# Two selective-scan layers with experts: first sums, sequence stores, planes and projection of the scan phase rearranged

### What does this kernel compute?

```python
def layer_conv(x):                       # x: 4 x 256 x 24 x 24
    seq = concat([token, pixel_shuffle(ln_c(x))])     # 4 x 2305 x 64
    u, z = split(seq @ in_proj.T);  u = silu(causal_conv4(u) + conv_b)
    dt, Bm, Cm = split(u @ x_proj.T);  dt = softplus(dt @ dt_proj.T + dt_b)
    h = exp(dt * A) * h + (dt * u) * Bm               # scan over 2305 steps
    y = (sum_n(h * Cm) + u * D) * silu(z)
    return pixel_unshuffle((y @ out_proj.T)[1:])      # 64 -> 256 channels
x = x + layer_conv0(x);  t = tokens(x);  t = t + moe0(ln_t(t))   # top 2 of 8, and a shared expert
x = x + layer_conv1(x);  t = tokens(x);  t = t + moe1(ln_t(t))   # top 1 of 8 with capacity
```

### What does the change do?

The planes of batches 0 to 2 are copied during the last chunk; those of batch 3 after the last gate. `wout` is read twice over, so that each matmul of the projection has 128 columns, of which the first 64 are used. Work for chunks past the last is left out, with the zero rows that they read. The second row buffer of the experts is no longer filled with zeros in the tail; the expert phase stores T there, and the second layer's front writes the sum of the two row buffers to T with GpSimd alone. In the front the sums of dt for chunk 0 come after group 5 instead of 6 in the first layer and after the last group in the second; `load_xs` waits for fewer tiles; the sequence of batches 2 and 3 is stored inside chunks 0 and 1.

```diff
+AT_PLANES = (3, 4, 6, 8, 10, 12)
...
-            pool.tensor_tensor(rows[:, t, :], rows[:, t, :], more[t // GT][:, t % GT, :], ALU.add).then_inc(summed, 1)
+            pool.tensor_tensor(T[:, t, :], rows[:, t, :], more[t // GT][:, t % GT, :], ALU.add).then_inc(ready, 1)
...
-        if l == 0:
-            dve.wait_ge(summed, t + 1)
-            ins = nc.vector.tensor_tensor(T[:, t, :], T[:, t, :], rows[:, t, :], ALU.add)
...
-        AT_W, AT_U0, AT_DT0, AT_U1, AT_DT1, AT_STEP0, AT_DTU0 = ((7, 11, 14, 18, 22, 6, 19), (99, 11, 14, 18, 22, 6, 23))[l]
+        AT_W, AT_U0, AT_DT0, AT_U1, AT_DT1, AT_STEP0, AT_DTU0 = ((7, 11, 14, 18, 22, 5, 19), (99, 11, 14, 18, 22, 8, 99))[l]
...
-            sp.wait_ge(placed, 2 * 4)
+            sp.wait_ge(placed, 2 * 3)
             sp.wait_ge(front_mm, mm_at(0, "z"))
             load_xs(1)
...
             replicate_bc(0)
+            store_dt(0)
             store_seq(1, 0)
-            store_dt(0)
-            for c in range(1, 3):
-                store_seq(1, c)
+            store_seq(1, 1)
             replicate_dt(0)
-            sp.wait_ge(placed, 2 * 5)
+            sp.wait_ge(placed, 2 * 4)
             sp.wait_ge(front_mm, mm_at(1, "z"))
             load_xs(2)
-            for c in range(3, CPB):
+            for c in range(2, CPB):
                 store_seq(1, c)
-            for c in range(CPB):
-                store_seq(2, c)
             store_bc(1)
-            for c in range(CPB):
-                store_seq(3, c)
             store_dt(1)
-            for b in range(B):
-                sp.wait_ge(seq_stored[b], 16 * (CPB if b else CPB - 3))
...
+                if k + 2 < B:
+                    for c in range(CPB):
+                        store_seq(k + 2, c)
...
-                for part in range(2):
-                    own = slice(JUNK + part * B * HW // 2, JUNK + (part + 1) * B * HW // 2)
-                    sp.dma_start(g["to"][1][own, :].rearrange("(p r) c -> p (r c)", p=P),
-                                 zeros[:, 0:B * HW // 2 // P * C]).then_inc(rows_stored, 16)
...
-                prep_dt(k + 2)
-                prep_bc(k + 2)
+                if k + 2 < NCH:
+                    prep_dt(k + 2)
+                    prep_bc(k + 2)
...
-                out = front[0:TT, t % 2, 0:C].rearrange("p (c q) -> p q c", q=R * R)
+                out = front[0:TT, t % 2, :].rearrange("p (q c) -> p q c", q=R * R)
+                twice = m["wout"][:, :].unsqueeze(1).broadcast_to([P, 2, DM])
                 for q in range(R * R):
-                    mm = nc.tensor.matmul(out[:, q, :], yp[:, b % 2, q, j * TT:(j + 1) * TT], m["wout"][:, :],
+                    mm = nc.tensor.matmul(out[:, q, :], yp[b][:, q, j * TT:(j + 1) * TT], twice,
                                           start=True, stop=True, skip_group_check=True)
...
+            def unshuffle(b, i):
+                act.wait_ge(y_ready, START + CPB * (b + 1))
+                src, dst = planes(b, i)
+                nc.scalar.activation(dst, src, ACT.Copy).then_inc(unshuffled, 1)
...
-            for b in range(B):
-                act.wait_ge(y_ready, START + NCH)
-                if b >= 2:
-                    act.wait_ge(projected, START + TPB * (b - 1))
-                for i in range(R):
-                    src, dst = planes(b, i)
-                    nc.scalar.activation(dst, src, ACT.Copy).then_inc(unshuffled, 1)
+                        if k == NCH - 1 and i in AT_PLANES:
+                            if i == AT_PLANES[0]:
+                                act.wait_ge(dbu_ready, START + ITEMS * k)
+                                act.wait_ge(hc_ready, START + ND * k)
+                                act.wait_ge(hcp_ready, START + NP_ * k)
+                            unshuffle(*divmod(AT_PLANES.index(i), R))
+            for i in range(R):
+                unshuffle(B - 1, i)
...
-                    nc.vector.tensor_tensor(T[:, s, :], T[:, s, :], front[0:TT, s % 2, 0:C], ALU.add).then_inc(added, 1)
+                    nc.vector.tensor_tensor(T[:, s, :].rearrange("p (c q) -> p c q", q=R * R), T[:, s, :].rearrange("p (c q) -> p c q", q=R * R),
+                                            front[0:TT, s % 2, :].rearrange("p (q c) -> p c q", q=R * R)[:, 0:DM, :], ALU.add).then_inc(added, 1)
...
+            def keep(k):
+                own = g["to"][1][bass.ds(k * (GT * TT) + JUNK, GT * TT), :]
+                sp.dma_start(own.rearrange("(n p) c -> p n c", p=TT), T[:, bass.ds(k * GT, GT), :]).then_inc(kept, 16)
```

More of the change, by code:

```diff
@@ L229, in expert_tiles @@
     T, LOADS = g["T"], NT // GT
-    fetched, ready, summed = [sem(f"fetched{k}") for k in range(LOADS)], sem("ready"), sem("summed")
+    fetched, ready = [sem(f"fetched{k}") for k in range(LOADS)], sem("ready")
     FROM = 2 if l == 0 else 1
@@ L251, in vector @@
     def vector(dve, t):
-        if l == 0:
-            dve.wait_ge(summed, t + 1)
-            ins = nc.vector.tensor_tensor(T[:, t, :], T[:, t, :], rows[:, t, :], ALU.add)
-        else:
+        if l == 1:
             dve.wait_ge(fetched[t // GT], 16)
-            ins = nc.vector.scalar_tensor_tensor(out=T[:, t, :], in0=rows[:, t, :], scalar=g["share"][:, t:t + 1],
-                                                 in1=T[:, t, :], op0=ALU.mult, op1=ALU.add)
-        ins.then_inc(ready, 1)
+            nc.vector.scalar_tensor_tensor(out=T[:, t, :], in0=rows[:, t, :], scalar=g["share"][:, t:t + 1],
+                                           in1=T[:, t, :], op0=ALU.mult, op1=ALU.add).then_inc(ready, 1)
     def nothing(*_):
@@ L287, in phase_mamba @@
         y = sb("y", [P, (NCH + 1) * TC])
-        yp = rep[:, REP_ROWS:2 * REP_ROWS, :].rearrange("p r n -> p (r n)")[:, 0:2 * R * R * HW].rearrange(
-            "p (b q n) -> p b q n", b=2, q=R * R)
+        free, used_last = (rep[:, i * REP_ROWS:(i + 1) * REP_ROWS, :].rearrange("p r n -> p (r n)") for i in (NCH % 2, 1 - NCH % 2))
+        yp = [(free[:, b * R * R * HW:(b + 1) * R * R * HW] if b < B - 1 else used_last[:, 0:R * R * HW]).rearrange(
+            "p (q n) -> p q n", q=R * R) for b in range(B)]
         stats, vare, mhalf = sb("stats", [TT, NT, 6]), sb("vare", [TT, NT]), sb("mhalf", [TT, GT])
@@ L335, in phase_mamba @@
         padded, token_loaded = sem("padded"), sem("token_loaded")
-        zeroed, rows_zeroed, rows_stored = sem("zeroed"), sem("rows_zeroed"), sem("rows_stored")
-        seq_stored, zeros_stored = [sem(f"seq_stored{b}") for b in range(B)], sem("zeros_stored")
+        rows_zeroed, rows_stored = sem("rows_zeroed"), sem("rows_stored")
+        seq_stored = [sem(f"seq_stored{b}") for b in range(B)]
         LAG = 2 * GT - 1
-        AT_W, AT_U0, AT_DT0, AT_U1, AT_DT1, AT_STEP0, AT_DTU0 = ((7, 11, 14, 18, 22, 6, 19), (99, 11, 14, 18, 22, 6, 23))[l]
+        AT_W, AT_U0, AT_DT0, AT_U1, AT_DT1, AT_STEP0, AT_DTU0 = ((7, 11, 14, 18, 22, 5, 19), (99, 11, 14, 18, 22, 8, 99))[l]
         block = ctx.enter_context(nc.Block())
@@ L351, in load_xs @@
                     else:
+                        b = k // CPB
+                        sp.wait_ge(seq_stored[b], 16 * (CPB if b else CPB - 3))
                         src = g["seq"][bass.ds(k, 1), :, s:s + CW - 1].rearrange("o c n -> (o c) n")
@@ L395, in _ @@
                 tiles["sync_weights"](sp, 0)
-                sp.wait_ge(zeroed, 1)
-                for k in range(NCH, NCH + 3):
-                    sp.dma_start(g["seq"][k], hc[0:DM, :, :].rearrange("p n c -> p (n c)")[:, 0:CW]).then_inc(zeros_stored, 16)
             sp.wait_ge(padded, 3)
@@ L410, in _ @@
             replicate_bc(0)
+            store_dt(0)
             store_seq(1, 0)
-            store_dt(0)
-            for c in range(1, 3):
-                store_seq(1, c)
+            store_seq(1, 1)
             replicate_dt(0)
-            sp.wait_ge(placed, 2 * 5)
+            sp.wait_ge(placed, 2 * 4)
             sp.wait_ge(front_mm, mm_at(1, "z"))
             load_xs(2)
-            for c in range(3, CPB):
+            for c in range(2, CPB):
                 store_seq(1, c)
-            for c in range(CPB):
-                store_seq(2, c)
             store_bc(1)
-            for c in range(CPB):
-                store_seq(3, c)
             store_dt(1)
-            for b in range(B):
-                sp.wait_ge(seq_stored[b], 16 * (CPB if b else CPB - 3))
-            if l == 0:
-                sp.wait_ge(zeros_stored, 16 * 3)
             tiles["room_free"](sp)
@@ L439, in _ @@
                 sp.wait_ge(step_loaded, replicas_before)
[L440 to L453, removed]
+                if k + 1 < NCH:
+                    replicate_dt(k + 1)
+                if k + 3 < NCH:
+                    sp.wait_ge(front_mm, mm_at(k + 2, "z"))
+                    load_xs(k + 3)
+                if k + 1 < NCH:
+                    sp.wait_ge(hc_ready, START + ND * k)
+                    sp.wait_ge(hcp_ready, START + NP_ * k)
+                    replicate_bc(k + 1)
+                if k + 2 < NCH:
```

(64 more changed lines are left out.)

### Where does the old version spend its time?

How to read it: one execution, slowest core, us unless ns; L and a number is a source line. 1 busy time by engine, 2 the same in 40 slices (tenths; PEclk the granted TensorE clock), 3 DMA queues, 4 the chain that set the end, 5 groups by cost and what they waited for, 6 DMA issues and landing times. The chain is left out here.

```text
span 1885.5 us, 22958 instructions
## 1 busy us (share of the span) xinstructions
PE 1604.2 (85%) x6552; PEld 1007.5 (53%) x6553; DVE 1228.2 (65%) x2028; ACT 1027.4 (54%) x1672; POOL 1168.9 (62%) x1141
## 2 busy tenths in 40 slices
PE   5688888888888999999992588888888888599996
PEld 3233333333348998888881233333333338466664
DVE  5799999999986521111115699999999987411112
ACT  4788888888861212222222888888888862112212
POOL 2599999999961002444436599999999972222310
PEclk9799999999995999999996799999999995599997
DMA  4888888888874005777765888888888873323413
GB/s 122 198 192 193 194 192 190 189 189 192 190 187 160 32 26 184 215 216 221 220 173 121 207 193 194 190 193 190 186 191 191 191 159 117 119 71 123 126 64 110
DMA packets 104693, 311.64 MB, mean 165 GB/s; under 512 B 19420, under 2 KB 74668, under 8 KB 93228
## 3 DMA queue, kind: packets, MB, share of 16 engines
q1 hardware_dynamic: 92056, 291.95, 64.2%
q0 software_dynamic: 12544, 18.63, 4.3%
HBM read 257.40 MB, written 51.68 MB: 164 GB/s over the span
## 5 line engine op out<-in xcount | busy, mean ns | idle before, releaser
L741 POOL TENSOR_TENSOR mamba_dbu<-mamba_rep 128x462 f32<-128x462 f32 x640 | 680.8, 1090 | 52.0 <-DMA mamba_rep<-bc_rows 26.3
L857 DVE TENSOR_TENSOR_SCAN mamba_state<-mamba_state,mamba_carry,mamba_dbu 128x462 f32<-128x462 f32 x440 | 500.5, 1169 | 20.2 <-POOL mamba_dbu L741 12.4
L548 PE MATMUL mamba_ysum<-mamba_hc,all_sel 128*128 128x462 f32 x880 | 395.3, 560 | 93.8 <-DVE mamba_hc L843 93.8
L663 ACT ACTIVATE mamba_state<-mamba_rep,all_m_acol 128x462 f32<-128x462 f32 x640 | 390.6, 638 | 150.5 <-DVE mamba_hc L843 108.8
L548 PEld LDWEIGHTS mamba_ysum<-mamba_hc,all_sel 128*128 128x128 f32 x880 | 160.8, 190 | 295.7 <-DVE mamba_hc L843 161.3
L843 DVE TENSOR_TENSOR mamba_hc<-mamba_state,mamba_rep 128x924 f32<-128x924 f32 (+1 forms) x240 | 247.0, 1029 | 0.0
L854 DVE TENSOR_TENSOR_SCAN mamba_last<-mamba_state,mamba_last,mamba_dbu 128x462 f32<-128x462 f32 x200 | 230.4, 1152 | 0.0
L1479 DVE TENSOR_TENSOR moe_h<-moe_sg,moe_up 128x512 f32<-128x512 f32 x62 | 42.6, 688 | 286.0 <-PE moe_up L1288 278.9
L736 POOL TENSOR_TENSOR mamba_hcp<-mamba_last,mamba_rep 128x462 f32<-128x462 f32 x200 | 214.7, 1073 | 0.6
L543 PE MATMUL mamba_ysum<-mamba_hcp,all_sel 128*128 128x462 f32 x400 | 187.7, 551 | 0.0
L1249 POOL DMA_INDIRECT token_rows<-moe_eo,moe_row x44 | 69.8, 1587 | 138.1 <-ACT moe_eo L1422 124.5
(11 more groups left out here) (245 smaller groups left out, 2463.7 us busy)
## 6 DMA issues: line engine op xcount, KB each, us to landing
mamba_rep<-bc_rows SPq DMA_DIRECT2D x168, 462.0 KB, 14.0
mamba_rep<-dt_rows SPq DMA_DIRECT2D x168, 462.0 KB, 7.8
weights_wgu<-in_L_gu_dram SPq DMA_DIRECT2D x88, 512.0 KB, 4.5
dt_rows<-mamba_dd SPq DMA_DIRECT2D x176, 115.5 KB, 2.3
weights_w<-in_L_w_dram SPq DMA_DIRECT2D x16, 1024.0 KB, 7.9
mamba_xs<-seq_scratch SPq DMA_DIRECT2D x80, 116.0 KB, 9.7
normed_rows<-xn SPq DMA_DIRECT2D x16, 288.0 KB, 6.2
weights_wd<-in_L_wd_dram SPq DMA_DIRECT2D x8, 512.0 KB, 8.6
```

The costliest lines, as they stand in the source:

```text
L548: nc.tensor.matmul(ysum[:, 0:TC], sel[:, i % NG, :], hc[:, hc_slot(k, n), :], start=False, stop=end).then_inc(hc_summed, 1)
L663: nc.scalar.activation(state[:, state_bank(k, i), 0:TC], rep[:, par * REP_ROWS + i % NG, :], ACT.Exp, scale=m["acol"][:, i:i + 1]).then_in ...
L741: pool.tensor_tensor(dbu[:, i % 4, :], rep[:, first + NG + i % NG, :], rep[:, first + 2 * NG + i // NG, :], ALU.mult).then_inc(dbu_ready, 1)
L857: nc.vector.tensor_tensor_scan(bank, bank, dbu[:, i % 4, :], carry[:, i:i + 1], ALU.mult, ALU.add).then_inc(scan_done, 1)
```

### How fast was the old version?

| what | value |
|---|---|
| median of three runs (lowest, highest) | 1888.4 us (1885.15, 1894.3) |
| profiled execution, its own time | 1887.94 us |
| its span, first to last instruction | 1885.5 us |
| mean granted TensorE clock | 0.932 |
| first layer: front, chunks, tail | 0 to 68, to 554, to 588 us |
| second layer's front, from its first loads | about 1000 to 1063 us |
| busy: PE, DVE, ACT, POOL | 85%, 65%, 54%, 62% |

### What happened to the run time?

Faster: a run takes 1.4% less time than it did.

The changed kernel takes 1864.39 us (median of four runs, 1863.52 to 1866.88), the kernel before 1887.24 us beside it (also of four): a ratio of 0.9863, 95% interval 0.9845 to 0.988. The profiled execution spans 1861.4 instead of 1885.5 us, 24.1 us less, and the mean granted clock is 0.941 instead of 0.932.

What follows compares the result with a forecast made beforehand. Bounds: VectorE in the chunk loop; ScalarE's copies, then TensorE at clock 0.50 in the tail; the wait for replicated rows in the fronts. Tails 21 plus fronts 9 made 30 us saved: 1858 us, range 1847 to 1875.

Steps and rivals of the forecast that it cites:

- The clock would stay up because TensorE streams without gaps: Tail projection: clock stays up as in the expert stage at 0.98; 24 tiles take about 22 us, each tail loses 10 to 11.
- The strongest way to the other side: Tail projection: clock falls to 0.50 anyway, each tail grows 7 or 8 us, kernel 1898 us; chance of slower 0.04.
- The fronts, 4 and 2 us, and 3 us more: Both fronts: replicated rows asked for sooner, about 4 us and 2 us; 3 more from second chunk's rows and 24 VectorE additions.
- The second chunk's rows and the 24 additions taken from VectorE, 3 us: Fronts: the second chunk's rows and 24 additions taken from VectorE were to save 3 us more.
- Residual stored in the expert stage: free: Expert stage: the rows of residual move into it at no cost, since its DMA share is 0.38.
- 21 + 9 = 30 us: Whole kernel: 21 us saved in the two tails together plus 9 us from the front terms, 30 us in all.

### Why was the prediction right in the tails and wrong in the fronts?

- **The main cause.** The gain comes from the two tails, 11.65 and 11.5 us of the 24.1 us. There TensorE no longer idles for 3.3 us while ScalarE copies planes, and because it doesn't, the granted clock stays at 1.00 (2.4 GHz) where it had fallen to 0.50 (1.2 GHz) some 2 us into the projection and stayed there to its end: 192 matmul records take 21.15 instead of 29.43 us. With the planes put back behind the last gate, and 64 columns, the kernel was within measurement of the one before (ratio 0.9988), and each tail was 15.2 us longer than with 64 columns and early planes, at a clock of 0.50 where it was 1.00.
- **The clock would stay up because TensorE streams without gaps.** Right, and so was the size: 10 to 11 us a tail were forecast, 11.65 and 11.5 were measured, at 0.875 us a tile where 0.87 was forecast. What the forecast did not ask is which half of the change does it. The early planes alone do: with them and 64 columns the clock stayed at 1.00 and a tail took 21.8 us, 2.1 us less than with 128. The Trainium skill, "TensorE: Matmul & The Clock Gate", section "Why this matters for your kernels", advises against long idle gaps between bursts of matmuls, since the clock drops for them; the traces agree, with a drop at each pause of 3.3 us before the projection and none there where the pause was taken away.
- **Doubled columns.** They are no part of the gain here; they cost 2.1 us a tail, as VectorE needs only 0.80 us a tile and TensorE then 0.875. They do pay where the pause stays: in the kernel before, 128 columns alone brought the clock back 3 to 4.5 us into the projection, each tail took 6.5 us less, and the time went to 0.9915 of before.
- **The strongest way to the other side, a clock of 0.50 at 128 columns and 1.7 us a tile.** It did not occur in the changed kernel. In the kernel before with 128 columns alone, where the pause was kept, it did for some 3 us: two additions were 1.71 us apart.
- **The fronts, 4 and 2 us, and 3 us more: wrong.** The forecast was that the rows of dt, for which the first decay waits, are asked for sooner in both layers. In the first layer they are, by 4.1 us (51.41 instead of 55.51 us), and the wait is gone, but the first scan comes only 2.4 us sooner, as ScalarE's own last table load ends at 65.52 instead of 63.86 us. In the second the step failed: they are asked for 2.7 us later, counted from the first load, because the change moves the sums of dt for chunk 0 behind the last group; the diff said so, and the prediction passed over it. That front became 3.3 us longer instead of shorter. In the changed kernel with only the sums, and the product that reads them, put back to their old places it took 60.4 us, 4.3 us less than before, and the kernel 0.9804 of before: the other parts of the change were worth the few us that the forecast gave them, and the move of the sums took them back. Nor had the sequence stores gone from before the rows, as the forecast had it: four of them stand before the replication in either layer, where five stood.
- **The second chunk's rows and the 24 additions taken from VectorE, 3 us.** They hardly show: between first scan and last gate 1.2 and 0.2 us were saved. VectorE's time in the second front fell from 41.46 to 31.45 us, but the front ends with the rows of dt.
- **Residual stored in the expert stage: free.** Right: that stage took 410.25 instead of 410.32 us at a DMA share of 0.47 instead of 0.38.

So 21 + 9 = 30 us was forecast and 23 to 24 us came: the tails 2 us better than forecast, the fronts and loops 9 us forecast and about 0.5 us measured (2.4 + 1.2 - 3.3 + 0.2). The forecast of 1858 us, range 1847 to 1875, held 1864.39 us because the tails are nearly the whole gain; the fronts added nothing to it.

What stays open is the size of the first layer's gain, since that front was not tried by itself. Its first scan came at 66.61 us in the changed kernel, and at 64.20, 64.11 and 66.59 us in three profiles of kernels that are the same up to there; in the old front it came at 69.03 and, in a second profile, at 70.59 us. So its 2.4 us are known to some 2.5 us only.

### What carries over to other kernels?

Look at what stands right before a stage that runs at half the clock: a pause of a few us can cost far more than its length (here, with 64 columns, a pause of 3.3 us made the projection behind it 12 us longer), and work that fills or removes it is worth more than a change to the slow stage. Where the pause can't be removed, wider matmuls are worth a try: here they brought the clock back, and without the pause they only added 2.1 us to the stage. And before counting on rows that are "asked for sooner", follow the producer: a transfer that takes 11 us to land must be asked for that much ahead, and putting its inputs behind the last group here made the front 7.6 us longer.

### What did the runs show of the hardware that was not expected?

With 64 columns behind a pause of 3.3 us, the clock did not come back in some 30 us of projection, though the profile shows TensorE busy without a gap at 0.50; with 128 columns in the kernel before it came back 3 to 4.5 us after the start, in both tails. Without the pause the same 64 columns kept 1.00 throughout. The Trainium skill, "TensorE: Matmul & The Clock Gate", section "What's actually happening", says that activity releases the throttle. The run with 128 columns agrees; the tails with a pause and 64 columns, in which the profile shows TensorE just as busy, do not show it. Why the width makes that difference stays open; the profile models the ends of matmuls, so its busy share may hide gaps.

With the work for empty chunks left out, TensorE is idler in the last chunks, and the granted clock dips there, where it was at 1.00 in the kernel before. Behind the gates before them (to 505.07 and 528.99 us) it now pauses 2.56 us, where it paused 0.50 us; the run with the planes put back behind the last gate has the same pauses and dips, so the early planes are not the cause. Windows of the changed kernel:

```profile
500.00:510.00 10.00, 6.75 (x13) 2.99 (x14) 10.00 (x13) 4.90 (x8) 9.46 (x10) 0.83 0.89 190
...
530.00:540.00 10.00, 8.19 (x17) 3.24 (x15) 10.00 (x14) 8.69 (x11) 9.74 (x11) 0.83 0.00 0
...
540.00:550.00 10.00, 6.66 (x16) 2.95 (x17) 8.44 (x10) 1.60 (x3) 3.96 (x4) 1.00 0.00 0
```

VectorE is busy without a gap in the first two and sets the pace, so the dips, to 0.83 on average, cost nothing that shows; in the window before the projection and through it the clock was at 1.00 again.
